# Graph network on one core: bf16 bias rows, a residual sum on TensorE, and 196 tiles of edges

## The edit

The first normalisation's bias is made in fp32 on all rows of a tile that is zero outside rows 0, 32 and 64, split into three bf16 parts whose sum is the fp32 value, one part on each of these rows, and added by one bf16 product with a 128x128 tile of ones. The second normalisation multiplies the input by the identity into a PSUM tile, adds the turned rows to it with four more products, and VectorE and ScalarE read the sum there; the shifted sum and the coefficients are separate phases on VectorE. The number of edge chunks is rounded up to 49 without a spare chunk or an even count, so 196 tiles; the order of the turns of the hyperbolic results is adapted to an odd count.

```diff
-        self.echunks = self.tiles * P // CH + 1
-        self.echunks += self.echunks % 2
+        self.echunks = -(-self.tiles * P // CH)
...
-def rows_product(nc, out, lhsT, w, bias, k):
+def rows_product(nc, out, lhsT, w, ones, bias):
...
-    return nc.tensor.matmul(out[:], k.ones[0:1, :], bias, start=False, stop=True, skip_group_check=True)
+    return nc.tensor.matmul(out[:], ones[:], bias, start=False, stop=True, skip_group_check=True)
...
-                for dst, src in ((wv_sb, wv[:, :]), (wo_sb, wo[:, :]), (bv_sb, column(bv)), (bo_sb, row(bo))):
+                for dst, src in ((wv_sb, wv[:, :]), (wo_sb, wo[:, :]), (bv_sb, column(bv))):
                     sp.dma_start(dst[:], src).then_inc(weights, 16)
+                sp.wait_ge(blank, 4)
+                for i in range(3):
+                    sp.dma_start(bo_sb[32 * i:32 * i + 1, :], row(bo)).then_inc(weights, 16)
...
-                for j in range(J):
-                    last = nc.vector.tensor_tensor(bias[0:1, j, :], psW[0:1, 3, :], bo_sb[:], ALU.add)
-                last.then_inc(used, 1)
+                nc.vector.tensor_tensor(bias[:], psW[:, 3, :], bo_sb[:], ALU.add).then_inc(used, 1)
+                dve.wait_ge(used, 2)
+                split_bias(nc, dve, halved, bias, rest, parts)
+                nc.vector.tensor_copy(bias16[:], parts[:, 0:1, :].broadcast_to([P, J, D])).then_inc(used, 1)
...
-                    norm.act_apply(act, xh[:, u, :, 0:D], x1[:, u], c, u).then_inc(h_done, 1)
-                each_phases(act, n, [scaled, None, normed], R)
+                    act.wait_ge(p_done, c + 1)
+                    norm.act_apply(act, xh[:, u, :, 0:D], psX[u][:].rearrange("p (j d) -> p j d", j=J), c, u).then_inc(h_done, 1)
+                each_phases(act, n, [(0, scaled), (3, normed), (2, root)], R)
...
-                    after(pe, x_done, c - 1)
+                    after(pe, h_done, c - R + 1)
+                    nc.tensor.matmul(psX[u][:], k.ident[:], xin[:, u].rearrange("p j d -> p (j d)"), start=True, stop=False,
+                                     skip_group_check=True)
                     for j in range(J):
-                        last = nc.tensor.transpose(psZ[u % 2][:, j * D:(j + 1) * D], z[:, u, j * P:(j + 1) * P], k.ident[:])
-                    last.then_inc(z_ps, 1)
+                        last = nc.tensor.matmul(psX[u][:, j * D:(j + 1) * D], z[:, u, j * P:(j + 1) * P], k.ident[:],
+                                                start=False, stop=j == J - 1, skip_group_check=True)
+                    last.then_inc(x_ps, 1)
...
-                    nc.vector.tensor_tensor(flat, psZ[u % 2][:], xin[:, u].rearrange("p j d -> p (j d)"), ALU.add).then_inc(x_done, 1)
-                    dve.wait_ge(x_done, c + 1)
-                    norm.dve_moments(dve, x1[:, u], c, u)
+                def measure(c, u):
+                    dve.wait_ge(x_ps, c + 1)
+                    norm.dve_moments(dve, psX[u][:].rearrange("p (j d) -> p j d", j=J), c, u)
                     sent(dve, hs, c, u)
-                    nc.vector.tensor_tensor(xh[:, u, :, D:2 * D], x1[:, u], every_row(shift_rows), ALU.add).then_inc(p_done, 1)
+                    nc.vector.tensor_tensor(xh[:, u, :, D:2 * D], psX[u][:].rearrange("p (j d) -> p j d", j=J), every_row(shift_rows),
+                                            ALU.add).then_inc(p_done, 1)
+
+                def coefs(c, u):
                     norm.dve_coefs(dve, c, u, lambda: after(dve, h_done, c - R + 1))
-                each_phases(dve, n, [None, add], R)
+                each_phases(dve, n, [(2, measure), (3, coefs)], R)
...
-    turns[-1] = turns[-1][:2] + ((0, t - 2),)
-    ready, c = t - 2, 0
+    ready, c = (t - 2) // 2 * 2, 0
+    turns[-1] = turns[-1][:2] + ((0, ready),)
+    if t % 2:
+        turns += [((t,), None, None), ((t + 1, t + 2), None, None)]
+        t += 3
```

More of the change, by code:

```diff
@@ L54, in __init__ @@
         self.tiles += self.tiles % 2
-        self.echunks = self.tiles * P // CH + 1
-        self.echunks += self.echunks % 2
+        self.echunks = -(-self.tiles * P // CH)
         self.T = self.echunks * J
         self.EP = self.T * P
-        assert self.EP > self.tiles * P and n_nodes + 1 <= P * LO
+        assert self.EP > n_edges and n_nodes + 1 <= P * LO
 def after(eng, sem, value):
@@ L225, in __init__ @@
         self.iota_i, self.ids = st.sb("iota_i", [P, LO], I32), st.sb("ids", [P, 2 * P], I32)
-        self.pad = st.sb("pad", [P, (s.EP // P - s.tiles) * REC])
+        self.pads = s.EP // P - s.tiles
+        self.pad = st.sb("pad", [P, self.pads * REC]) if self.pads else None
         self.hot_hi, self.hot_lo = st.sb("hot_hi", [P, R, P], BF16), st.sb("hot_lo", [P, R, LO], BF16)
@@ L256, in sp_load @@
                          self.weight[full * P:s.E].rearrange("(t e) -> t e", t=1)).then_inc(self.loaded, 16)
-        sp.wait_ge(self.padded, 2)
-        sp.dma_start(self.rec[s.tiles * P:s.EP, :].rearrange("(p t) r -> p (t r)", p=P), self.pad[:]).then_inc(self.pad_sent, 16)
+        if self.pads:
+            sp.wait_ge(self.padded, 2)
+            sp.dma_start(self.rec[s.tiles * P:s.EP, :].rearrange("(p t) r -> p (t r)", p=P), self.pad[:]).then_inc(self.pad_sent, 16)
     def sp_end(self, sp):
-        sp.wait_ge(self.pad_sent, 16)
+        if self.pads:
+            sp.wait_ge(self.pad_sent, 16)
     def pool_clear(self, pool):
@@ L271, in pool_clear @@
         pool.iota(self.ids[:], [[P, 2 * P]], base=0, channel_multiplier=1).then_inc(self.iotas, 1)
-        pool.memset(self.pad[:], 0.0).then_inc(self.padded, 1)
-        pool.wait_ge(self.padded, 1)
-        pool.memset(self.pad[:].rearrange("p (t r) -> p t r", r=REC)[:, :, REC_KEY], float(s.N)).then_inc(self.padded, 1)
+        if self.pads:
+            pool.memset(self.pad[:], 0.0).then_inc(self.padded, 1)
+            pool.wait_ge(self.padded, 1)
+            pool.memset(self.pad[:].rearrange("p (t r) -> p t r", r=REC)[:, :, REC_KEY], float(s.N)).then_inc(self.padded, 1)
     def dve_split(self, dve):
@@ L732, in first_norm @@
         wvT, wmean, wc = st.sb("wvT", [P, D]), st.sb("wmean", [P, D]), st.sb("wc", [P, D])
-        bv_sb, bo_sb = st.sb("bv", [P, 1]), st.sb("bo", [1, D])
-        bias = st.sb("bias", [1, J, D])
+        bv_sb, bv_cols, bo_sb = st.sb("bv", [P, 1]), st.sb("bv_cols", [P, P]), st.sb("bo", [P, D])
+        bias, rest, parts = st.sb("bias", [P, D]), st.sb("rest", [P, D]), st.sb("parts", [P, 2, D], BF16)
+        bias16, ones16 = st.sb("bias16", [P, J, D], BF16), st.sb("ones16", [P, P], BF16)
         headi = st.sb("headi", [P, D], I32)
@@ L739, in first_norm @@
         weights, prep, mixed, used = st.sem("weights"), st.sem("prep"), st.sem("mixed"), st.sem("used")
+        blank, halved = st.sem("blank"), st.sem("halved")
         xl = [st.sem(f"xl{i}") for i in range(R)]
@@ L769, in _ @@
             def _(pool):
+                pool.memset(bo_sb[:], 0.0).then_inc(blank, 1)
+                pool.memset(bv_cols[:], 0.0).then_inc(blank, 1)
+                pool.memset(parts[:], 0.0).then_inc(blank, 1)
+                pool.memset(ones16[:], 1.0).then_inc(blank, 1)
                 pool.iota(headi[:], [[-1, D]], base=D, channel_multiplier=1).then_inc(prep, 1)
@@ L780, in _ @@
                 nc.vector.tensor_scalar(mean[:], mean[:], 0.0, 1.0 / HEADS, ALU.is_equal, ALU.mult).then_inc(prep, 1)
+                dve.wait_ge(blank, 4)
+                dve.wait_ge(weights, 16 * 6)
+                for i in range(3):
+                    last = nc.vector.tensor_copy(bv_cols[:, 32 * i:32 * i + 1], bv_sb[:])
+                last.then_inc(prep, 1)
                 dve.wait_ge(mixed, 2)
@@ L824, in _ @@
             def _(pe):
-                pe.wait_ge(weights, 16 * 4)
-                pe.wait_ge(prep, 4)
+                pe.wait_ge(weights, 16 * 6)
+                pe.wait_ge(prep, 5)
                 nc.tensor.transpose(psW[:, 0, :], wv_sb[:], k.ident[:]).then_inc(mixed, 1)
@@ L830, in _ @@
                 nc.tensor.matmul(psW[:, 2, :], wvT[:], wmean[:], start=True, stop=True).then_inc(mixed, 1)
-                nc.tensor.matmul(psW[0:1, 3, :], bv_sb[:], wmean[:], start=True, stop=True).then_inc(mixed, 1)
-                pe.wait_ge(used, 2)
+                nc.tensor.matmul(psW[:, 3, :], bv_cols[:], wmean[:], start=True, stop=True).then_inc(mixed, 1)
+                pe.wait_ge(used, 3)
                 def turn(c, u):
@@ L843, in mix @@
                     after(pe, y_sb, c - 1)
-                    rows_product(nc, psY[u % 2], hT[:, u], wc, bias[:].rearrange("a j d -> a (j d)"), k).then_inc(y_ps, 1)
+                    rows_product(nc, psY[u % 2], hT[:, u], wc, ones16, bias16[:].rearrange("p j d -> p (j d)")).then_inc(y_ps, 1)
                 each_phases(pe, n, [turn, mix], R)
@@ L1456, in second_norm @@
         uin, z = st.sb("uin", [P, R, CH]), st.sb("z", [P, R, CH])
-        xin, x1 = (st.sb(v, [P, R, J, D]) for v in ("xin", "x1"))
+        xin = st.sb("xin", [P, R, J, D])
```

(42 more changed lines are left out.)

## The program it belongs to

```python
edge_index = jnp.stack([src, dst])
h = jnp.maximum(_layernorm(x, axis=-1), 0.0)
x = x + _L0_gnn_ref(h, ..., edge_index, batch0, 0)   # attention over edges, batch norm, MLP, batch norm
h = jnp.maximum(_layernorm(x, axis=-1), 0.0)
x = x + _L1_gnn_ref(h, edge_index, ...)              # messages relu([h_src, h_dst] @ W + b), summed by dst, MLP
h = jnp.maximum(_layernorm(x, axis=-1), 0.0)
x = x + _L2_gnn_ref(h, edge_index)                   # Moebius additions, in the order of the edges
h = jnp.maximum(_layernorm(x, axis=-1), 0.0)
x = x + _L3_gnn_ref(h, edge_index, edge_weight, edge_attr_50, ...)   # filtered messages
return x
```

## Where the time went without the edit

| what | value |
|---|---|
| median of 3 runs | 5688.95 us (5684.14 to 5696.76) |
| the profiled execution, its time and its span | 5677.78 us, 5675.7 us |
| TensorE (PE) busy | 3624.1 us, 64% of the span |
| VectorE (DVE) busy | 4018.4 us, 71% |
| ScalarE (ACT) busy | 3023.4 us, 53% |
| GpSimd (POOL) busy | 2944.0 us, 52% |
| moved by DMA | 705.30 MB, mean 124 GB/s |

### Profiler output for the unedited kernel

One profiled execution on the slowest core, in us unless ns is written; L12 is line 12 of the kernel. 1 busy time (PEld: TensorE's weight loads), 2 busy tenths in 40 slices (PEclk: granted clock), 3 DMA queues, 4 the chain that ended last, 5 costly groups with the idle time before them and its releaser, 6 DMA issues. The chain is left out here.

```text
span 5675.7 us, 89789 instructions
## 1 busy us (share of the span) xinstructions
PE 3624.1 (64%) x16661; PEld 2233.7 (39%) x16673; DVE 4018.4 (71%) x15372; ACT 3023.4 (53%) x8931; POOL 2944.0 (52%) x2843
## 2 busy tenths in 40 slices
PE   8977533999998878999933477766400005347764
PEld 5623201999995433444421355543200001114342
DVE  7789765999997982222277677778578877848763
ACT  7815300555554544554477555555356655559752
POOL 0017676566664553222200377647777755467477
PEclk9989855999999999999955699988655556569996
DMA  7802111000004763333388788876322224332122
GB/s 267 278 19 48 40 50 43 30 30 31 30 30 106 196 168 86 92 93 90 94 291 293 260 285 279 282 236 191 125 76 76 77 69 136 99 112 68 47 81 68
DMA packets 515400, 705.30 MB, mean 124 GB/s; under 512 B 129144, under 2 KB 289066, under 8 KB 515220
## 3 DMA queue, kind: packets, MB, share of 16 engines
q1 hardware_dynamic: 422676, 555.57, 31.1%
q0 software_dynamic: 92544, 147.98, 9.2%
HBM read 389.30 MB, written 329.33 MB: 127 GB/s over the span
## 5 line engine op out<-in xcount | busy, mean ns | idle before, releaser
L1394 POOL DMA_INDIRECT edge_from_rows<-normed_stream,edge_twice x200 | 209.2, 1046 | 492.0 <-DVE edge_twice L1665 385.0
L1378 DVE SCALAR_TENSOR_TENSOR mlp_u<-mlp_psU,mlp_b,mlp_t 128x512 f32<-128x512 f32 x98 | 73.5, 750 | 532.8 <-PE mlp_psU L1345 532.8
L1363 ACT ACTIVATE mlp_g<-mlp_psG,mlp_b 128x512 f32<-128x512 f32 x392 | 269.5, 687 | 332.4 <-PE mlp_psG L1339 331.9
L1394 POOL DMA_INDIRECT mlp_attr_rows<-in_edge_attr,dst_edge x200 | 199.3, 996 | 468.9 <-DMA attr_sorted<-mlp_attr_rows 429.4
L1010 POOL DMA_INDIRECT attend_hs<-normed,attend_gidx x200 | 282.1, 1411 | 220.0 <-ACT attend_gidx L1092 187.6
L1158 PE MATMUL attend_psM<-ident,attend_prod 128*128 128x128 f32 x3200 | 390.1, 275 | 0.8 <-DVE attend_prod L1080 0.8
L1158 PEld LDWEIGHTS attend_psM<-ident,attend_prod 128*128 128x128 f32 x3200 | 382.8, 192 | 3.7 <-DVE attend_prod L1080 1.4
L2486 PE MATMUL fold_psF<-dst_through,ones 128*128 128x1 f32 x2 | 0.6, 348 | 582.8 <-PEq L141 582.8
L1339 PE MATMUL mlp_psG<-mlp_t,mlp_w 128*128 128x512 f32 x784 | 354.7, 595 | 13.9 <-ACT mlp_t L1357 13.9
L1345 PE MATMUL mlp_psU<-mlp_g,mlp_w 128*128 128x512 f32 x784 | 352.3, 592 | 0.0
L1401 POOL DMA_INDIRECT out<-fold_y,dst_last x200 | 198.5, 993 | 220.8 <-ACT fold_y L2454 164.3
(11 more groups left out here) (578 smaller groups left out, 12720.6 us busy)
## 6 DMA issues: line engine op xcount, KB each, us to landing
normed_stream<-norm_xh SPq DMA_DIRECT2D x98, 512.0 KB, 2.9
edge_xh<-normed_stream SPq DMA_DIRECT2D x196, 256.0 KB
norm_xin<-in_x SPq DMA_DIRECT2D x194, 256.0 KB, 2.9
own_rows<-edge_rows SPq DMA_DIRECT2D x50, 512.0 KB
update_xh<-own_rows SPq DMA_DIRECT2D x50, 512.0 KB, 3.9
normed<-norm_h SPq DMA_DIRECT2D x98, 256.0 KB, 2.6
attended<-norm_y SPq DMA_DIRECT2D x98, 256.0 KB, 2.7
moments_y<-attended SPq DMA_DIRECT2D x98, 256.0 KB
```

The lines of the kernel that those rows point to most:

```text
L1363: nc.scalar.activation(g[:, u % 2, m, :], psG[m][:], ACT.Gelu, bias=b1[:, m:m + 1]).then_inc(G_sb, 1)
L1394: pool.indirect_dma_start(out=dst, out_offset=None, in_=table, in_offset=bass.IndirectOffsetOnAxis(ap=idx, axis=0), bounds_check=bound, oo ...
```

## Expected

The prediction took the kernel as a row of stages whose gains add, the normalisations bound by TensorE, then transfers and ScalarE, and by VectorE, then transfers: -8 -27 -55 = -90 us, so 5600 us, range 5560 to 5645.

## Timing with the edit

The edit saved 1.8% of the run time.

The changed kernel takes 5587.16 us (median of 4 runs, 5583.80 to 5593.05) against 5687.53 us (also of 4 runs): the ratio is 0.9822, 95% interval 0.9805 to 0.9839, about 100 us less. The profiled executions span 5675.7 and 5583.9 us, so the two traces account for 91.8 us of it. The table cuts both spans at the first transfer or first instruction of each stage.

A forecast was written before the change was run, and what follows sets the result against it.

The forecast's parts named there:

- Pricing a tile by the spacing of the gathers and scatters: Edge stages, 200 to 196 tiles: attention 3.8 us a tile, -15 us; hyperbolic messages 2.6, -10; last update 1.3, -5.
- four other edge stages lose a chunk each: Four edge stages besides attention, hyperbolic messages and last update: a chunk each at the last update's 5.3 us, -21 us.
- the term that took only 12 us off: First normalisation: transfers and ScalarE come next, at most 9% can go, 2.53 to 2.30 us a chunk; 12 us taken off.
- the longer preparation: First normalisation: preparing the bias takes longer and gives 4 us back, leaving -8 us.
- the floor: Second normalisation: transfers, 0.84 of 3.58 us, allow no less than 3.0 us a chunk; 3.27 expected, -30 us.
- the filling of the stage: Second normalisation: the deeper pipeline gives 3 us back from the 30 us gained.
- The part of the step that spoke of hiding waits behind separate phases: Second normalisation: the split into phases hides VectorE's wait for ScalarE's root; no size of its own.
- the part on the addition: Second normalisation: the addition, 0.69 us a chunk, leaves VectorE, which is busy 270 of 340 us.
- The feared case: Second normalisation: TensorE's clock stays at 0.50, 2.2 us become 4.4 a chunk, stage grows 80 us, about 5706 us; slower 0.03.
- The upper end of the range: Whole kernel: 5645 us if the normalisations give nothing.
- the two terms that give back: Both normalisations: 4 us back for the longer bias preparation in the first, 3 us for the deeper pipeline in the second.

## Looking back

### Why the prediction was right in the total and wrong in three of its parts

The main cause of the measured 100 us is the edge work: with 196 tiles in place of 200 and nothing else changed, the kernel took 0.9902 of its time (0.9881 to 0.9923), about 56 us less. The bf16 bias alone gave 0.9954 and the second normalisation alone 0.9968; the three ratios multiply to 0.9825, and 0.9822 was measured, so the parts add. The forecast was 90 us, and 5600 us for a measured 5587.

- **196 tiles, forecast -55 us, measured about -56 timed and -47 between the two profiles.** Pricing a tile by the spacing of the gathers and scatters held: attention lost 14.3 us for 15, the hyperbolic messages 11.9 for 10, the last update 5.6 for 5. The step "four other edge stages lose a chunk each" missed in one of the four: the edge messages lost nothing. That stage runs its 98 node chunks beside the edge chunks; without the fiftieth edge chunk the last edge store came 10 us earlier (means of three profiles and of five), and the node chunks then took 27 to 30 us to drain where they had taken 18 to 22. The hyperbolic results lost 1.1 us in the changed kernel for 4 forecast.
- **First normalisation, forecast -8 us, measured -18.** The mechanism was right: TensorE was busy all the time, and the bias product, 1.14 us a chunk, was on its path. It now takes 0.38 us. Mis-sized was the term that took only 12 us off. The chunk, by the spacing of its stores, went from 2.58 to 2.40 us, 17 us in all, down to ScalarE's work (202.6 us busy of 210), the last chunks drained 4 us sooner, and the longer preparation gave back 3 us where 4 were counted. With the bf16 bias and nothing else changed the stretch took 373.8 us for 391.6.
- **Second normalisation, forecast -27 us, measured -21, and the reason given was wrong.** The forecast credited the addition taken from VectorE, called the transfers the floor, at 3.0 us a chunk, and expected 3.27 us a chunk, a figure between the floor and the 3.58 us of before that no term gives. By the spacing of the stores the chunk went from 3.57 to 3.32 us, 25 us in all, and the filling of the stage took 3 us more, as counted. Leaving the addition on VectorE and only setting the phases apart gave the same stage, 337.8 us for 338.2 with the sum on TensorE. The part of the step that spoke of hiding waits behind separate phases is what earned the gain (with only the phases set apart ScalarE's wait for VectorE's coefficients fell from 48.0 us to 2.9, VectorE's for ScalarE's root from 30.5 to 6.7); the part on the addition earned nothing. What bound the changed stage was a loop through the in-order queue: the load of a chunk stands behind the store of a chunk that ScalarE has only just written, and ScalarE could use it 4.06 us after its issue in the round that was followed. The loop is in the kernel before too, where ScalarE waited 39.9 us for loads and 48.0 us for VectorE's coefficients; its own price there was not measured. Storing one turn later, with no other edit, took the stage from 341.2 to 274.6 us and the kernel to 5527.68 us.
- **The floor of 3.0 us from the busy share of transfers was false.** The reckoning was share 0.84 of 3.58 us. With the store later the stage moved 394 GB/s with a share of 1.03 on 2.64 us a chunk, below that floor. The share does not hold its ratio to the bytes: 291 GB/s showed 0.84 and 312 showed 0.91, but 394, 26% more, showed only 13% more, 1.03. The Trainium skill, "Perfetto Trace Analysis", section "Identifying the Most-Contended Engine", says to judge DMA by HBM utilization instead of occupancy, which it calls misleading because there are 16 engines; these three rows agree. The Trainium skill, "HBM Reference", section "Specifications (TRN2)", gives about 425 GB/s for a core that streams alone; the fastest of these stretches moved 394 GB/s, and none reached that figure.
- **The clock of TensorE.** The feared case, 4.4 us of TensorE a chunk at the lower level, did not come: with 62% of the stretch busy (191.5 of 310 us) the granted clock was 0.98, where 31% before had gone with 0.50. The two products took 2.26 us a chunk (113.4 + 108.0 over 98), for 2.2 forecast.
- **Stretches forecast at nothing.** The two that sort and plan lost 4.2 and 3.5 us in the changed kernel. With the bf16 bias alone they were 2.6 and 3.1 us shorter, with 196 tiles alone 0.8 and 1.5; why is not known.
- **The upper end of the range.** 5645 us for normalisations that give nothing does not follow from the terms: 5689 less 55 is 5634, or 5641 with the 7 us of the two terms that give back.

That the total came out within 13 us is partly luck: a first normalisation that gave 10 us more, and about 8 us from stretches that were forecast at nothing, offset a second one that gave 6 us less and an edge stage that gave nothing. The timed gain is also 9 us larger than the one between the profiles.

### What to carry to other kernels

When no engine of a stage is busy throughout and one waits a little for the load of every chunk, follow the queue that issues the loads: a store in the same queue that waits for fresh results holds back the load behind it, and move the store one turn later if the ring of buffers allows it. It cost little here: VectorE waited 9.7 us of 240 for a buffer whose store had not landed. Open such a loop before moving work between engines: here moving the addition to TensorE was worth nothing with the loop closed and 48 us with it open. When a count of chunks falls, look at what runs beside them and has to drain at the end of the stage.

### What the runs showed of the hardware that was not expected

The same transfers went from 312 to 394 GB/s when the store moved one turn later: the queue of loads and stores then waited 31.1 us of 240 for ScalarE's application where it had waited 135.6 us of 310, and the median time from the issue of a store to its landing rose from 3.0 to 4.6 us. ScalarE's application of scale and bias to 128x128 took 449 ns from PSUM and 478 ns from SBUF (medians). VectorE's moments and its addition of a row took the same from PSUM as from SBUF, 284 for 281 ns and 658 for 659 ns (means).
